# A selective-scan stage: the gate through ScalarE to GpSimd, the normalisation on ScalarE, polynomial products respread, first u loaded early

**Trace summary.** The page is one execution under the profiler, slowest core; times in us unless marked ns, Lnnn a source line. Parts: engine busy times, 40 slices in busy tenths (PEclk is TensorE's granted clock), DMA queues, the critical chain, the costliest instruction groups (busy, mean ns, idle before and its releaser), DMA issues.

```text
span 6875.8 us, 82011 instructions
## 1 busy us (share of the span) xinstructions
PE 5135.9 (75%) x27178; PEld 4219.9 (61%) x27178; DVE 5001.3 (73%) x4122; ACT 3635.0 (53%) x7638; POOL 3593.2 (52%) x1679
## 2 busy tenths in 40 slices
PE   6999983656665666566666656665289999999999
PEld 5666653445554554455445555554178898889888
DVE  5656647999999999999999999998743223322332
ACT  3333335777777777777777767675123233323332
POOL 1111116888888888888888888887201111111111
PEclk9999986877787777777777777677599999999999
DMA  2222232223222322222232222221102112211220
GB/s 88 94 88 94 94 86 69 71 62 74 64 71 60 74 63 75 63 70 67 71 67 67 67 69 69 66 70 38 57 19 75 41 48 75 73 47 47 75 70 7
DMA packets 385307, 454.72 MB, mean 66 GB/s; under 512 B 30387, under 2 KB 312115, under 8 KB 384530
## 3 DMA queue, kind: packets, MB, share of 16 engines
q1 hardware_dynamic: 364946, 414.84, 21.9%
q0 software_dynamic: 20096, 36.68, 2.9%
HBM read 332.12 MB, written 122.88 MB: 66 GB/s over the span
## 4 chain that ended last, share of the span: by engine, by line
PE 28%; issue 19%; DVE 18%; POOL 17%; DMA 1%; POOLq 0%; DVEq 0%; SPq 0%; ACT 0%; ACTq 0%
POOL buffer L575 9%; DVE banks L1444 8%; DVE buffer L1455 7%; PE banks L1283 4%; PE banks L1299 4%; PE banks L1281 4%; PE banks L1301 4%; PE banks L1300 4%; PE banks L1282 4%; POOL buffer L590 3%; POOL buffer L567 2%; DMA buffer<-z_d 1%; POOL buffer L583 1%; POOL buffer L595 1%; POOL buffer L628 1%
## 5 line engine op out<-in xcount | busy, mean ns | idle before, releaser
L575 POOL TENSOR_TENSOR buffer<-buffer 128x2048 f32<-128x2048 f32 x512 | 2135.7, 4173 | 414.5 <-ACT buffer L867 401.0
L1455 DVE TENSOR_TENSOR_SCAN buffer<-buffer,banks 128x2056 f32<-128x2056 f32 x512 | 2269.0, 4432 | 30.6 <-DVE banks L1444 6.4
L875 ACT ACTIVATE buffer<-buffer 128x256 f32<-128x256 f32 x4096 | 1685.5, 495 | 8.0 <-issue 8.0
L1117 PE MATMUL banks<-buffer 128*128 128x128 f32 x8192 | 1370.1, 339 | 101.5 <-POOL buffer L575 100.9
L1117 PEld LDWEIGHTS banks<-buffer 128*128 128x128 f32 x8192 | 1293.6, 182 | 176.7 <-POOL buffer L575 120.6
L1444 DVE TENSOR_TENSOR banks<-banks,buffer 128x2048 f32<-128x2048 f32 x512 | 1174.9, 2295 | 0.3 <-issue 0.2
L1129 PE MATMUL banks<-buffer 128*128 128x128 f32 x512 | 161.1, 413 | 1193.9 <-DVE buffer L1466 1190.5
L724 POOL DMA_INDIRECT out_dram<-buffer x80 | 130.4, 1630 | 1584.4 <-DVE buffer L1762 1213.6
L994 ACT ACTIVATE buffer<-banks,buffer 128x256 f32<-128x256 f32 (+1 forms) x640 | 296.7, 466 | 1197.6 <-PE banks L1283 1197.6
L1129 PEld LDWEIGHTS banks<-buffer 128*128 128x128 f32 x512 | 69.1, 189 | 1311.3 <-DVE buffer L1466 1248.9
L1283 PE MATMUL banks<-buffer 128*128 128x256 f32 (+1 forms) x2560 | 713.4, 279 | 2.0 <-issue 2.0
(11 more groups left out here) (204 smaller groups left out, 9103.4 us busy)
## 6 DMA issues: line engine op xcount, KB each, us to landing
buffer<-xdbl_d SPq DMA_DIRECT2D x256, 384.0 KB, 7.3
buffer<-in_w SPq DMA_DIRECT2D x64, 1024.0 KB, 7.7
z_d<-buffer SPq DMA_DIRECT2D x32, 1024.0 KB, 6.2
u_d<-buffer SPq DMA_DIRECT2D x32, 1024.0 KB, 6.0
buffer<-xdbl_d SPq DMA_DIRECT2D x128, 256.0 KB, 4.9
buffer<-u_d SPq DMA_DIRECT2D x256, 128.0 KB, 2.1
buffer<-z_d SPq DMA_DIRECT2D x256, 128.0 KB, 2.2
buffer<-in_x SPq DMA_DIRECT2D x32, 512.0 KB, 4.6
```

The costliest lines, as they stand in the source:

```text
L575: pool.tensor_tensor(hv, hv, Crep[b][:, h * HN:(h + 1) * HN, :], ALU.mult)\
L875: ins = act.activation(seg(dA[h])[:, n, 1:SEG], delta[b][:, c, :], ACT.Exp, scale=A_neg[:, c * NS + h * HN + n:c * NS + h * HN + n + 1])
L1117: ins = pe.matmul(yT_ps[:, a * P:(a + 1) * P], seg(hb[(2 * c + h) % 4])[:, k, 1 + a * P:1 + (a + 1) * P], ident, start=False, stop=(h == 1 ...
L1455: dve.tensor_tensor_scan(hb[(2 * c + h) % 4], dA[h], banks[:, 0:HN * SEG], 0.0, ALU.mult, ALU.add)\
```

**Timings so far.**

| what | value |
|---|---|
| time, median of 3 (lowest, highest) | 6875.4 us (6872.1, 6886.73) |
| the profiled execution | 6877.6 us, its span 6875.8 us |
| busy over the span: VectorE, GpSimd, ScalarE, TensorE | 73%, 52%, 53%, 75% |
| first scan of stage B starts, last ends (timeline, chain) | 1064.1 us, 4796.1 us |
| VectorE idle in 1250 to 4700, sum over its groups | 55.0 us |
| GpSimd busy in 1250 to 4700, sum over its groups | 3004.6 us |

**Computes.**

```python
# Mamba layer on x (2 x 512 channels x 4096 tokens); D_INNER 1024, D_STATE 16
delta = softplus(dt @ dt_proj_w.T + dt_proj_b)
A = -exp(A_log)
# per token: h = exp(delta A) h + delta u B ;  y = sum over n of h C
y = selective_scan(u, delta, A, B, C) + u * D_skip
y = y * silu(z)                     # the gate
x = x + y @ out_proj_w.T
t = tokens(x)
tn = (t - mean) / sqrt(var + 1e-5)  # normalised per token
logits = tn @ gate_w.T + gate_b     # 8 experts, top 2, each with a capacity
t = t + weighted sum of expert(tn)  # 512 -> 2048 -> gelu -> 512
```

**Change tried.** VectorE's gate becomes two steps: ScalarE copies y out of PSUM (twice per group together with 8 columns of logits beside it), and GpSimd multiplies the copy with z and adds the logits' bias. The two passes of the normalisation go from GpSimd to ScalarE, into halves 1 and 2 of the group after. The squares and products of the polynomial are spread over more halves; those of a group's second four units now run partly in the group itself. u and z have loads and semaphores of their own; the first u is loaded ahead of B and C, those come in halves for the first group, and the output weights are loaded later. TensorE's side work moves to other halves.

```diff
-        BC_EDGES = (0, 3, 6, 9, 12, 14, 16)
+        BC_EDGES = (0, 3, 6, 8, 11, 14, 16)
         BC_PIECES = len(BC_EDGES) - 1
-        PE_DT = (0, 1, 6, 7)
-        PE_OUT = (2, 4)
-        PE_TR = (8, 10)
-        PE_LOGIT = (10, 12)
-        ACT_DT = (3, 4, 10, 11)
-        ACT_SQUARE = (5, 7, 9, 11, 13, 15)
-        POOL_LOG = (3, 4, 6, 8, 8, 10, 10, 12, 14, 14)
+        HALF_PIECES = BC_EDGES.index(HN)
+        PE_TR = (1, 2)
+        PE_DT = (3, 4, 11, 12)
+        PE_LOGIT = (4, 6)
+        LOGIT_C = (1, 2)
+        PE_OUT = (5, 8)
+        ACT_NORM = (1, 2)
+        ACT_TNT = (4, 5)
+        ACT_DT = (6, 7, 14, 15)
+        ACT_X1 = (10, 13)
+        ACT_RS = 15
+        SQUARE_AFTER = {8: (0, 0), 10: (0, 1), 12: (0, 2)}
+        SQUARE_SELF = {0: (1, 0), 2: (1, 1), 4: (1, 2)}
+        LOG_AFTER = {6: (0, 0), 7: (0, 1), 9: (0, 2), 11: (0, 3), 12: (0, 4), 14: (1, 0), 15: (1, 1)}
+        LOG_SELF = {1: (1, 2), 3: (1, 3), 4: (1, 4)}
         LOG_STEPS = len(LOG_SQUARES) + 2
         B_CONSTANTS = 6 + 2 * len(LOG_SQUARES) + 1 + len(LN_CONSTANTS)
-        ACT_X1 = (7, 9)
-        DVE_STATS = (7, 9)
-        POOL_EPS = 9
-        ACT_RS = 12
-        POOL_NEWTON = 11
-        POOL_NORM = (12, 13)
-        ACT_TNT = (12, 13)
-        DVE_LOGITS = (13, 15)
+        DVE_STATS = (10, 12)
+        POOL_EPS = 12
+        POOL_NEWTON = 14
...
-            def load_unit(q, b, c):
+                        .then_inc(sem(f"B_{name}_first" if head and piece < HALF_PIECES else f"B_{name}_loaded{b}"), 16)
+
+            def load_u(q, b, c):
                 n = NB * CI * q + CI * b + c
+                r = c % RING
+                at_least(sp, sem("B_summed"), 2 * (n - RING) + 1)
+                sp.dma_start(u_t[r], u_d[c * P:(c + 1) * P, tok(q, b)]).then_inc(sem(f"B_u_loaded{r}"), 16)
+
+            def load_z(q, b, c):
+                n = NB * CI * q + CI * b + c
+                r = c % RING
                 at_least(sp, sem("B_gated"), n - RING + 1)
-                r = c % RING
-                for t, d in ((u_t, u_d), (z_t, z_d)):
-                    sp.dma_start(t[r], d[c * P:(c + 1) * P, tok(q, b)]).then_inc(sem(f"B_uz_loaded{r}"), 16)
+                sp.dma_start(z_t[r], z_d[c * P:(c + 1) * P, tok(q, b)]).then_inc(sem(f"B_z_loaded{r}"), 16)
...
+                    load_z(q, b, c)
+                    if c < CI - 1:
+                        load_u(q, b, c + 1)
+                    elif not last:
+                        load_u(*after(q, b), 0)
+                    if c == 1 and first:
+                        sp.dma_start(out_w, out_wT.rearrange("(c p) m -> p c m", p=P)).then_inc(sem("B_out_w_loaded"), 16)
...
             load_dt(0, 0)
-            for which in ("b", "c"):
-                for piece in range(BC_PIECES):
-                    load_bc(0, 0, piece, which)
-                if which == "b":
-                    load_dt(0, 1)
-                    s_w = sem("B_weights_loaded")
-                    sp.dma_start(dsk, D_skip).then_inc(s_w, 16)
-                    sp.dma_start(gate_w, gate_wT.rearrange("(k p) e -> p k e", p=P)).then_inc(s_w, 16)
-                    sp.dma_start(gate_bb, gate_b.broadcast_to([P, NE])).then_inc(s_w, 16)
-            sp.dma_start(out_w, out_wT.rearrange("(c p) m -> p c m", p=P)).then_inc(sem("B_out_w_loaded"), 16)
+            load_u(0, 0, 0)
+            s_w = sem("B_weights_loaded")
+            sp.dma_start(dsk, D_skip).then_inc(s_w, 16)
+            for half in range(2):
+                for which in ("b", "c"):
+                    for piece in range(half * HALF_PIECES, (half + 1) * HALF_PIECES):
+                        load_bc(0, 0, piece, which)
+            load_dt(0, 1)
+            sp.dma_start(gate_w, gate_wT.rearrange("(k p) e -> p k e", p=P)).then_inc(s_w, 16)
+            sp.dma_start(gate_bb, gate_b.broadcast_to([P, NE])).then_inc(s_w, 16)
...
+            def gate(q, b, c):
+
+                n = NB * CI * q + CI * b + c
+                r = c % RING
+                pool.wait_ge(sem("B_y_moved"), n + 1)
+                pool.wait_ge(sem(f"B_z_loaded{r}"), 16 * (q * (NB * CI // RING) + (CI * b + c) // RING + 1))
+                if c == 0:
+                    at_least(pool, sem("B_out_done"), TT * (2 * q + b - 1))
+                if c == HC:
+                    at_least(pool, sem("B_out_done"), TT * (2 * q + b))
+                pool.tensor_tensor(yg[b][c], y_sb[c % 2][:, 0:TC], z_t[r], ALU.mult).then_inc(sem("B_gated"), 1)
+
+            def keep_logits(q, b, a, source):
+                j0 = (q * TT + (b * (L // P) + a)) * NE
+                pool.wait_ge(sem("B_weights_loaded"), 48)
+                pool.tensor_tensor(logits[:, bass.ds(j0, NE)], source[:, TC:TC + NE], gate_bb, ALU.add)\
+                    .then_inc(sem("B_logits_kept"), 1)
...
-            def normalise(q, b, a):
-
-                g = 2 * q + b
-                if a == 0:
-                    pool.wait_ge(sem("B_newton"), 5 * g + 5)
-                    at_least(pool, sem("B_transposed"), TT * g)
-                    at_least(pool, sem("B_tokens_stored"), 32 * g)
-                pool.tensor_tensor(tn[:, a, :], x1[:, a, :], mean_of(a).broadcast_to([P, DIM]), ALU.subtract)                    .then_inc(sem("B_centred"), 1)
-                pool.wait_ge(sem("B_centred"), TT * g + a + 1)
-                pool.tensor_tensor(tn[:, a, :], tn[:, a, :], rs[:, a:a + 1].broadcast_to([P, DIM]), ALU.mult)                    .then_inc(sem("B_normed"), 1)
...
+                        times_c(q, b, c, h, first)
                         if not first:
                             if s == POOL_EPS:
                                 guard_variance(*before(q, b))
                             if s == POOL_NEWTON:
                                 refine_rstd(*before(q, b))
-                            if s in POOL_NORM:
-                                normalise(*before(q, b), POOL_NORM.index(s))
+                        if s in LOG_SELF:
+                            log_step(q, b, *LOG_SELF[s])
+                        if not last and s in LOG_AFTER:
+                            log_step(*after(q, b), *LOG_AFTER[s])
+                        if h == 1:
+                            if c >= 2:
+                                gate(q, b, c - 2)
+                                if c - 2 in LOGIT_C and not first_pair(q):
+                                    keep_logits(q - 1, b, LOGIT_C.index(c - 2), y_sb[c % 2])
+                            elif not first:
+                                gate(*before(q, b), CI - 2 + c)
 
             for k in range(LOG_STEPS):
                 log_step(0, 0, 0, k)
             input_u(0, 0, 0)
-            for k in range(LOG_STEPS):
+            for k in range(2):
                 log_step(0, 0, 1, k)
...
+            def copy_y(q, b, c):
+
+                n = NB * CI * q + CI * b + c
+                act.wait_ge(sem("B_y_ready"), n + 1)
+                at_least(act, sem("B_gated"), n - 1)
+                cols = TC
+                if c in LOGIT_C and not first_pair(q):
+                    act.wait_ge(sem("B_logits_done"), TT * (2 * (q - 1) + b) + LOGIT_C.index(c) + 1)
+                    cols += NE
+                if c - 2 in LOGIT_C and not first_pair(q):
+                    act.wait_ge(sem("B_logits_kept"), TT * (2 * (q - 1) + b) + LOGIT_C.index(c - 2) + 1)
+                act.activation(y_sb[c % 2][:, 0:cols], y_lg_ps[:, 0:cols], ACT.Copy).then_inc(sem("B_y_moved"), 1)
...
+            def normalise(q, b, a):
+
+                g = 2 * q + b
+                if a == 0:
+                    act.wait_ge(sem("B_newton"), 5 * g + 5)
+                    at_least(act, sem("B_transposed"), TT * g)
+                    at_least(act, sem("B_tokens_stored"), 32 * g)
+                act.activation(tn[:, a, :], x1[:, a, :], ACT.Identity, scale=-1.0, bias=mv[:, 2 * a:2 * a + 1])\
+                    .then_inc(sem("B_centred"), 1)
+                act.wait_ge(sem("B_centred"), TT * g + a + 1)
+                act.activation(tn[:, a, :], tn[:, a, :], ACT.Identity, scale=rs[:, a:a + 1]).then_inc(sem("B_normed"), 1)
...
+                        if not first_pair(q):
+                            if s in ACT_NORM:
+                                normalise(q - 1, b, ACT_NORM.index(s))
+                            if s in ACT_TNT:
+                                copy_tnT(q - 1, b, ACT_TNT.index(s))
+                        if s in SQUARE_SELF:
+                            square(q, b, *SQUARE_SELF[s])
...
                 copy_yT(STEPS - 1, 1, c)
+                copy_y(STEPS - 1, 1, c)
+            for a in range(TT):
+                normalise(STEPS - 1, 0, a)
             for a in range(TT):
                 copy_x1(STEPS - 1, 1, a, bank[a])
             copy_tnT(STEPS - 1, 0, 0)
+            copy_lg(0)
             token_rstd(STEPS - 1, 1)
             copy_tnT(STEPS - 1, 0, 1)
+            copy_lg(1)
+            for a in range(TT):
+                normalise(STEPS - 1, 1, a)
```

(145 more changed lines are left out.)

**Estimate beforehand.** The prediction took VectorE to bound the scan stage and summed 6875 - 106 (gates) - 28 (start) + 9 (end) = 6750 us. Its range was 6,710 to 6,805 us in 8 of 10 cases, faster 0.90.

**Outcome.** Change in run time: -1.1%.

The kernel after takes 6806.4 us (median of 4 runs, 6804.3 to 6809.1), the kernel before 6880.4 us (median of 4, one run more than above); the ratio is 0.9893, 95% interval 0.9876 to 0.9911. That is 74 us faster, where 125 us were forecast, from 6,875 to 6,750.

The account below looks back on a forecast made before the run.

Parts of the forecast that it names:

- The gates: Scan stage, VectorE: 256 gates of 0.414 us removed, all on the path, 106 us less.
- What else came off VectorE in the loop: Scan stage, VectorE: 64 logit additions also removed, called tiny and given no time of their own.
- GpSimd and ScalarE take the work: Scan stage: GpSimd keeps up with some 104 us of 113 per group; ScalarE stays below nine tenths.
- The start: Start of scan stage: with u loaded early the first scan starts near 1,036 instead of 1,064, 28 us less.
- The end: End of scan stage: late normalisation moves a store and the residual's load, each about 4.6 us, onto the chain; 9 us more.
- The rival that the prediction named: Scan stage: gates holding GpSimd 1.5 us each make a group 120 us instead of 116.6, kernel 6,950; slower had 0.07.

**Why the prediction was right in its direction and wrong in its size.**

The forecast was 6,750 us from four steps: 106 us less on VectorE by the gates, GpSimd and ScalarE able to take the work, 28 us less at the start, 9 us more at the end. The kernel took 6806.4 us.

- **The gates (failed).** The step said that VectorE's order has no other place to lose the gates' 0.414 us each, so that all 106 us lie on the path. It has such a place. The scan waits until the product ahead of it is written; an instruction that needs nothing of that product starts 0.18 us earlier than the scan could. The gate stood there, and delayed the scan by 0.15 us. With the gate gone a unit (128 channels, two scans) takes 14.21 us instead of 14.34 or 14.35. In the first two and last two of the 32 groups, which stand outside the program's loop, a gate delayed the scan by only 0.05 us. That makes about 0.14 x 224 + 0.05 x 32 = 33 us, not 106. With a product of the gate's shape put back in that place the kernel after took 31.9 us more, with the same product at a place where the wait was already filled 66.7 us more.
- **What else came off VectorE in the loop (mis-sized).** The 64 logit additions were called tiny; they cost 0.08 us each from start to start, 5 us. That the statistics for the normalisation, no longer behind a gate, would now fill gaps themselves was not seen: 62 times about 0.18 us, 11 us. Together 33 + 5 + 11 = 49 us; the stretch from the first scan's start to the last one's end got 49.4 us shorter. The agreement is closer than the working, as smaller differences cancel in it: the first group alone got 3.6 us shorter, more than its eight gates explain, and the 28 groups of the program's loop each gained about 0.1 us less than these terms say.
- **GpSimd and ScalarE take the work (right).** GpSimd waited 395 us for ScalarE's copies in the 3450 us looked at, more than the 367 before, and with its gates taken out altogether the kernel took 6808.1 us against 6808.7 with them. ScalarE was busy for 76% of that stretch, and the scans waited 3.5 us for it. The rival that the prediction named, gates that hold GpSimd for 1.5 us each, did not come about: a gate took 0.73 us, without idle time ahead of it. The rival's 120 us of GpSimd for a group were not right by its own figures either: 104 us with eight gates at 1.5 us instead of 0.73 are about 110.
- **The start (right).** The first scan began at 1032.9 us instead of 1064.1: 31.2 us for the 28 forecast. From the ready delta to that scan it took 4.9 us instead of 33.6, which is 28.7 us by the earlier loads; the other 2.4 us come from a delta that was ready earlier in this execution. In a second execution of the same kernel it was ready 5.7 us later than here.
- **The end (right in its mechanism, in its size in part by luck).** The stretch from the last scan's end to the routing went from 35.9 to 44.9 us, 9.0 us for the 9 forecast, and the store and the load stand on the chain. But these took 3.73 and 3.28 us, 7.0 together, where 4.6 each had been assumed; other work on the chain made up the rest.

The main cause of the measured gain is thus a scan stage that is bound by VectorE as before and lost 49.4 us between its first scan's start and its last scan's end, of which the gates made only about 33, plus 31.2 us of an earlier first scan (28.7 of them by the earlier loads), less 9.0 us at the end. The gain fell short of the forecast because a gate of 0.41 us had stood in a wait that VectorE has anyway, and cost 0.05 to 0.14 us. The profile before had the answer in its timeline: VectorE's groups between 1250 and 4700 us add up to 3,520 us of busy time in a window of 3,450, since the records of neighbours overlap, here by 0.08 to 0.09 us, and the scan of a unit's other half, with no gate ahead of it, starts about 2.4 us after its product begins, against 2.54 with one.

**What to carry to other kernels.**

Price an instruction that is to leave a saturated engine by the start of its successor with and without it, read from the timeline at two places that differ in just that, not by its mean duration. In this kernel an independent short instruction between a producer and its consumer on VectorE cost about a third of its recorded time or less: look for such a gap, and leave the instruction there or put another one into it, before moving it to a neighbour. The fixed wait at the stage's beginning was the safer gain: its size could be read off the trace to about 1 us, once the moment at which the stage began, which differs between executions, was taken out.

**What the runs showed of the hardware.**

One VectorE instruction, 128x256 in fp32 with one input from PSUM and 0.41 us on record, cost 0.12 us per execution between a product and the scan that waits for it, and 0.26 us behind another short instruction, in the same loop. The Trainium skill, page "VectorE: DVE Perf Modes", section "The DRAIN you can't avoid", reports a chain of eight copies that took the same time with a semaphore after each and with one after the last, so that the semaphores cost nothing extra there. This trace shows another side of it, a wait on the instruction just ahead: the waiting scan starts 2.39 us after its product's start, the instruction that does not wait 2.21 us, so the wait costs 0.18 us, and here it decided what 256 instructions fewer were worth. No run here repeats the page's chain of copies.

In the first two and the last two groups, which stand outside the program's loop, the profile names an idle time of 0.20 us ahead of the scans where the loop's is about 0.09, and the waiting scan starts 2.49 us after its product's start instead of 2.39. No run looked into that, and its cause stays open.
